# Two sets of mixer tables, with the next chunk's angles and scaling spread between the present blocks

## What was changed

`pim`, `vj_a`, `vj_b`, `pre` and `za` get two sets, chosen by the chunk's parity. VectorE takes over the reduction of the "a" angles from GpSimd. The work for the next chunk stands between the blocks of the present one: "p" angles after the first block, "a" angles after the second, scaling of "j" and "p" after the third, scaling of "a" after the fourth. ScalarE does the "p" sines ahead of the "a" sines. To make room, `step_sc`, `inv2` and `w_sq` move into `vt1`'s memory, which is unused at that time.

```diff
-        pim = sb("pim", [P, HC, NI])
-        vj_a = sb("vj_a", [P, HC, NJ])
-        vj_b = sb("vj_b", [P, HC, NJ])
+        pim = sb("pim", [P, 2, HC, NI])
+        vj_a = sb("vj_a", [P, 2, HC, NJ])
+        vj_b = sb("vj_b", [P, 2, HC, NJ])
...
+        step_sc, inv2, w_sq = gt[:, 6:10, :], gt[:, 10, :], gt[:, 11, :]
+
+        pre = [ctx.enter_context(nc.psum_tensor(f"pre{i}", [P, HC, NI], F32)) for i in range(2)]
+        za = [ctx.enter_context(nc.psum_tensor(f"za{i}", [P, NB, 2, HB * NA], F32)) for i in range(2)]
...
                 if n % NB == 0 and n + NB < NBLK:
                     angles(n // NB + 1, "j")
-                    angles(n // NB + 1, "a")
...
                 move_out(first, 0)
                 if more:
-                    trigonometry(chunk + 1, "a")
+                    trigonometry(chunk + 1, "p")
                 move_out(first, 1)
                 if more:
-                    trigonometry(chunk + 1, "p")
+                    trigonometry(chunk + 1, "a")
...
                 if name == "j":
-                    if chunk:
-                        dve.wait_ge(vt1_ready, NB * chunk)
-                        dve.wait_ge(w_ready, NB * chunk)
-                        dve.wait_ge(vt2_ready, TT * NB * chunk)
+                    if chunk >= 2:
+                        dve.wait_ge(vt1_ready, NB * (chunk - 1))
+                        dve.wait_ge(w_ready, NB * (chunk - 1))
+                        dve.wait_ge(vt2_ready, TT * NB * (chunk - 1))
...
             step_factors()
+            for name in GROUPS:
+                scale_tables(0, name)
             for chunk in range(NCH):
-                for name in GROUPS:
-                    scale_tables(chunk, name)
-                for i in range(NB):
-                    products(chunk * NB + i)
-                    if i == 1 and chunk + 1 < NCH:
-                        reduce_angles(chunk + 1, "p")
+                more = chunk + 1 < NCH
+                products(chunk * NB)
+                if more:
+                    reduce_angles(chunk + 1, "p")
+                products(chunk * NB + 1)
+                if more:
+                    reduce_angles(chunk + 1, "a")
+                products(chunk * NB + 2)
+                if more:
+                    scale_tables(chunk + 1, "j")
+                    scale_tables(chunk + 1, "p")
+                products(chunk * NB + 3)
+                if more:
+                    scale_tables(chunk + 1, "a")
```

More of the change, by code:

```diff
@@ L116, in token_mixer @@
         z_tmp = sb("z_tmp", [P, 2, HC, NA])
-        step_sc = sb("step_sc", [P, 4, SEQ])
         g_re = sb("g_re", [P, SEQ])
         g_im = sb("g_im", [P, SEQ])
-        inv2 = sb("inv2", [P, SEQ])
-        w_sq = sb("w_sq", [P, SEQ])
         wts = sb("wts", [P, 2, 2 * HB, BATCH * NA])
@@ L130, in token_mixer @@
         gt = scratch.rearrange("q (k s) -> q k s", s=SEQ)
-        pre = ctx.enter_context(nc.psum_tensor("pre", [P, HC, NI], F32))
-        za = ctx.enter_context(nc.psum_tensor("za", [P, NB, 2, HB * NA], F32))
+        step_sc, inv2, w_sq = gt[:, 6:10, :], gt[:, 10, :], gt[:, 11, :]
+        pre = [ctx.enter_context(nc.psum_tensor(f"pre{i}", [P, HC, NI], F32)) for i in range(2)]
+        za = [ctx.enter_context(nc.psum_tensor(f"za{i}", [P, NB, 2, HB * NA], F32)) for i in range(2)]
         ypsum = [ctx.enter_context(nc.psum_tensor(f"ypsum{i}", [P, HE // 2, NV], F32)) for i in range(2)]
@@ L230, in _ @@
                         vt2[:, n % 2, t * HE:(t + 1) * HE].rearrange("q h (i j) -> q h i j", i=NI),
-                        pim[:, h:h + HE, :].unsqueeze(3).to_broadcast([P, HE, NI, NJ]),
-                        vj_b[:, h:h + HE, :].unsqueeze(2).to_broadcast([P, HE, NI, NJ]),
+                        pim[:, n // NB % 2, h:h + HE, :].unsqueeze(3).to_broadcast([P, HE, NI, NJ]),
+                        vj_b[:, n // NB % 2, h:h + HE, :].unsqueeze(2).to_broadcast([P, HE, NI, NJ]),
                         ALU.mult).then_inc(vt2_ready, 1)
@@ L379, in step_factors @@
                 g = [gt[:, k, :] for k in range(6)]
[L380 to L383, removed]
+                link(dve.tensor_tensor(inv2, wr, wr, ALU.mult))
+                link(dve.tensor_tensor(w_sq, wi, wi, ALU.mult))
+                link(dve.tensor_tensor(inv2, inv2, w_sq, ALU.add))
+                link(dve.reciprocal(w_sq, inv2))
                 dve.tensor_scalar(inv2[lo], w_sq[lo], 2.0, None, ALU.mult)
@@ L398, in step_factors @@
                 link(dve.scalar_tensor_tensor(out=g[5], in0=g[5], scalar=-1.0, in1=g[3], op0=ALU.mult, op1=ALU.subtract))
-                dve.tensor_tensor(g_re[:], g[4], inv2[:], ALU.mult)
-                link(dve.tensor_tensor(g_im[:], g[5], inv2[:], ALU.mult))
+                dve.tensor_tensor(g_re[:], g[4], inv2, ALU.mult)
+                link(dve.tensor_tensor(g_im[:], g[5], inv2, ALU.mult))
             def scale_tables(chunk, name):
+                b = chunk % 2
                 ta, tb, m = group(tab_a, name), group(tab_b, name), group(mag, name)
@@ L406, in scale_tables @@
                 if name == "j":
-                    if chunk:
-                        dve.wait_ge(vt1_ready, NB * chunk)
-                        dve.wait_ge(w_ready, NB * chunk)
-                        dve.wait_ge(vt2_ready, TT * NB * chunk)
-                    dve.tensor_tensor(vj_a[:], ta, m, ALU.mult)
-                    dve.tensor_tensor(vj_b[:], tb, m, ALU.mult).then_inc(scaled, 1)
+                    if chunk >= 2:
+                        dve.wait_ge(vt1_ready, NB * (chunk - 1))
+                        dve.wait_ge(w_ready, NB * (chunk - 1))
+                        dve.wait_ge(vt2_ready, TT * NB * (chunk - 1))
+                    dve.tensor_tensor(vj_a[:, b], ta, m, ALU.mult)
+                    dve.tensor_tensor(vj_b[:, b], tb, m, ALU.mult).then_inc(scaled, 1)
                 elif name == "p":
-                    dve.tensor_tensor(pre[:], ta, m, ALU.mult)
-                    dve.tensor_tensor(pim[:], tb, m, ALU.mult).then_inc(scaled, 1)
+                    dve.tensor_tensor(pre[b][:], ta, m, ALU.mult)
+                    dve.tensor_tensor(pim[:, b], tb, m, ALU.mult).then_inc(scaled, 1)
                 else:
@@ L419, in scale_tables @@
                     gi = g_im[:, hs].unsqueeze(2).to_broadcast([P, HC, NA])
-                    z = [za[:, :, r, :].rearrange("q b (h a) -> q b h a", a=NA) for r in range(2)]
+                    z = [za[b][:, :, r, :].rearrange("q b (h a) -> q b h a", a=NA) for r in range(2)]
                     blocks = [v.rearrange("q (b h) a -> q b h a", b=NB) for v in (ta, tb, gr, gi, z_tmp[:, 0], z_tmp[:, 1])]
@@ L433, in products @@
             def products(n):
-                b = n % 2
+                b, c = n % 2, n // NB % 2
                 h0 = n % NB * HB
@@ L439, in products @@
                     vt1[:, b].rearrange("q h (i j) -> q h i j", i=NI),
-                    pre[:, h0:h0 + HB, :].unsqueeze(3).to_broadcast([P, HB, NI, NJ]),
-                    vj_a[:, h0:h0 + HB, :].unsqueeze(2).to_broadcast([P, HB, NI, NJ]),
+                    pre[c][:, h0:h0 + HB, :].unsqueeze(3).to_broadcast([P, HB, NI, NJ]),
+                    vj_a[:, c, h0:h0 + HB, :].unsqueeze(2).to_broadcast([P, HB, NI, NJ]),
                     ALU.mult).then_inc(vt1_ready, 1)
@@ L446, in products @@
                     cbuf[:, n % CSLOTS].unsqueeze(3).to_broadcast([P, 2 * HB, BATCH, NA]),
-                    za[:, n % NB].rearrange("q r (h a) -> q (r h) a", a=NA).unsqueeze(2).to_broadcast([P, 2 * HB, BATCH, NA]),
+                    za[c][:, n % NB].rearrange("q r (h a) -> q (r h) a", a=NA).unsqueeze(2).to_broadcast([P, 2 * HB, BATCH, NA]),
                     ALU.mult).then_inc(w_ready, 1)
```

## The program it belongs to

```python
def _L0_tok_ref(C, log_dt, log_w_real, w_imag, L):        # H, N, L = 256, 64, 512
    dt = jnp.exp(log_dt)
    Cc = C[..., 0] + 1j * C[..., 1]                        # (16, 256, 64)
    w = -jnp.exp(log_w_real) + 1j * w_imag
    dtA = w * dt[:, None]
    K = dtA[:, :, None] * jnp.arange(L)
    Cm = Cc * (jnp.exp(dtA) - 1.0) / w
    K = jnp.einsum('chn,hnl->chl', Cm, jnp.exp(K))
    return 2 * K.real

h = _L0_tok_ref(x, L0_tok_log_dt, L0_tok_log_w_real, L0_tok_w_imag, 512)
h = h + attention(layernorm(h))
h = h + feed_forward(layernorm(h))
```

## The kernel as it stood

| what | us |
|---|---|
| median of three runs | 1840.28 (1838.75 to 1840.31) |
| the profiled execution's own time; its span | 1842.6; 1840.8 |
| first products of the four chunks start at | 35.09, 72.46, 109.83, 148.36 |
| scaling of the first chunk, with GpSimd idle | 28.45 to 34.95 |
| VectorE, one `vt1` or `wts` of a block, from start to start | 2.2 |
| VectorE, the "p" angles of the second chunk | 43.89 to 47.58 |
| VectorE, the "a" angles of the first chunk | 18.13 to 19.34 |
| GpSimd, the "j" angles of the second chunk | 38.91 to 42.76 |
| TensorE, the last three blocks of the first chunk | 51.56 to 72.74 |
| TensorE idle before the second chunk's first block | 4.25, released by VectorE `wts` |

### Its profile

The page is one execution under the profiler, slowest core; times in us unless marked ns, Lnnn a source line. Parts: engine busy times, 40 slices in busy tenths (PEclk is TensorE's granted clock), DMA queues, the critical chain, the costliest instruction groups (busy, mean ns, idle before and its releaser), DMA issues. The chain is left out here.

```text
span 1840.8 us, 31286 instructions
## 1 busy us (share of the span) xinstructions
PE 1708.5 (93%) x10912; PEld 1410.2 (77%) x10912; DVE 782.6 (43%) x2369; ACT 817.7 (44%) x2172; POOL 662.4 (36%) x897
## 2 busy tenths in 40 slices
PE   1889699999999999999999986999999999999998
PEld 1888577777877778778778765888888888888887
DVE  8776256665555655566655552111211121112111
ACT  5651265655565655566555553232323232232321
POOL 2884154444454443454544437820202020101110
PEclk9999899999999999999999997999999999999999
DMA  1342101111001111001110004310101010101010
GB/s 52 120 129 93 39 1 35 36 35 35 13 24 35 36 35 32 12 28 36 36 35 24 13 35 150 119 69 0 68 0 68 0 68 0 68 0 68 4 42 23
DMA packets 64170, 79.10 MB, mean 43 GB/s; under 512 B 4657, under 2 KB 38065, under 8 KB 64049
## 3 DMA queue, kind: packets, MB, share of 16 engines
q1 hardware_dynamic: 61888, 71.33, 11.6%
q10 hardware_dynamic: 2160, 6.23, 1.2%
HBM read 43.98 MB, written 33.55 MB: 42 GB/s over the span
## 5 line engine op out<-in xcount | busy, mean ns | idle before, releaser
L1157 DVE TENSOR_TENSOR g_lo<-g_raw,g_hi 128x512 fp32r<-128x512 f32 x128 | 98.6, 770 | 545.4 <-ACT g_hi L1149 545.4
L1146 ACT ACTIVATE g_raw<-up_bank,b 128x512 f32<-128x512 f32 x128 | 88.3, 690 | 497.5 <-PE up_bank L1177 497.5
L706 POOL TENSOR_SCALAR probs<-probs,recips 128x128 f32<-128x128 f32 (+1 forms) x512 | 211.0, 428 | 199.5 <-DVE recips L902 199.5
L786 ACT ACTIVATE probs<-probs,neg_max 128x128 f32<-128x128 f32 (+1 forms) x512 | 226.7, 446 | 13.3 <-DVE neg_max L897 12.3
L1175 PE MATMUL up_bank<-x_hi,up_hi 128*128 128x512 f32 x512 | 201.2, 393 | 13.6 <-POOL up_lo L1126 13.5
L1177 PE MATMUL up_bank<-x_hi,up_lo 128*128 128x512 f32 x512 | 202.7, 396 | 0.0
L1187 PE MATMUL out_bank<-down_hi,g_hi 128*128 128x512 f32 x512 | 202.6, 396 | 0.0
L1188 PE MATMUL out_bank<-down_lo,g_hi 128*128 128x512 f32 x512 | 202.5, 396 | 0.0
L1189 PE MATMUL out_bank<-down_hi,g_lo 128*128 128x512 f32 x512 | 202.4, 395 | 0.0
L1176 PE MATMUL up_bank<-x_lo,up_hi 128*128 128x512 f32 x512 | 200.9, 392 | 0.0
L1110 POOL TENSOR_TENSOR x_lo<-x_raw,x_hi 128x512 fp32r<-128x512 f32 x28 | 35.4, 1288 | 422.9 <-ACT x_hi L1141 422.9
(11 more groups left out here) (173 smaller groups left out, 3393.0 us busy)
## 6 DMA issues: line engine op xcount, KB each, us to landing
mixed<-ystage SPq DMA_DIRECT2D x32, 256.0 KB, 2.0
h_sb<-mixed SPq DMA_DIRECT2D x32, 256.0 KB, 4.1
h_dram<-h_sb SPq DMA_DIRECT2D x16, 512.0 KB, 2.8
x_dram<-x_t SPq DMA_DIRECT2D x16, 512.0 KB, 3.7
x_raw<-x_dram SPq DMA_DIRECT2D x32, 256.0 KB, 5.7
res<-h_dram SPq DMA_DIRECT2D x8, 1024.0 KB, 5.6
out<-res SPq DMA_DIRECT2D x32, 256.0 KB, 2.1
wraw<-weights ACTq DMA_DIRECT2D x10, 512.0 KB, 4.3
```

The costliest lines, as they stand in the source:

```text
L706: ins = pool.tensor_scalar(probs[:, n % RING, cols], probs[:, n % RING, cols], recips[:, n, t:t + 1], 1.0, ALU.mult, ALU.mult)
L786: ins = act.activation(probs[:, n % RING, cols], probs[:, n % RING, cols], ACT.Exp, bias=neg_max[:, n, t:t + 1], scale=-1.0, accum_out=sum ...
```

## Measured

Run time went up by 0.63%.

The kernel after takes 1850.72 us, the median of four runs (1849.18 to 1851.99); the kernel before, run beside it, takes 1839.51 us (1836.69 to 1840.31). The ratio is 1.0063, with a 95% interval of 1.0046 to 1.0081: slower by about 11 us. The profiled spans are 1849.9 and 1840.8 us.

What follows compares the result with a forecast made beforehand. VectorE was taken to bound each mixer chunk: 28.8 us of work plus 12.5 of waits, 41.3 us against 37.37. Three chunks losing 3 to 4 us each make about 10 us slower: 1850 us, range 1834 to 1860.

Steps and rivals of the forecast that it cites:

- By these sums alone three chunk boundaries would give back some 25 us: Mixer chunk ends: the second set of tables takes the 4.25 us TensorE gap off the path, ignoring engine exclusion.
- 1.5 us of waits in the 'p' angles, 4 in the 'a' angles, 7 in scaling.: Mixer, VectorE: estimated waits on GpSimd per chunk, 12.5 us added to 28.8 us of work; scaling means "j" and "p".
- TensorE waits for the late fourth block.: Mixer, each chunk's fourth block: TensorE is held up because VectorE's chunk becomes 41.3 us.
- Three chunks lose 3 to 4 us each: Mixer: the loss per chunk against today's 37.37 us, making the kernel about 10 us slower.
- Together 36.6 us: hardly under today's 37.37, so nearly nothing is to be gained.: Mixer chunk: GpSimd's 26.3 us plus about 10.3 us of VectorE's two-operand work, which exclude one another.
- The rival, that GpSimd's products do not hold VectorE up,: Mixer: without those waits, chunks near 30 us, kernel about 1818 us; chance of faster by over 0.2%: 0.17.
- when VectorE reads two SBUF operands: Mixer: the condition under which VectorE and GpSimd exclude one another; each scaling operation may wait 1.9 to 2.4 us.

## Looking back

### Why the prediction was right

The forecast was slower by about 10 us, 1850 us; measured were 1850.72 us against 1839.51. The main cause of the loss is that VectorE and GpSimd exclude one another where VectorE does not read from PSUM: the change moved VectorE's scaling, which but for its first instruction used to run beside an idle GpSimd, and the "a" angles into stretches where GpSimd is busy. VectorE's waits inside its instructions rose from 2.5 to 12.8 us a chunk, more than the 7.2 us of idle time that the change removed. When the four scalings of "j" and "p" were made to read one operand from PSUM, at the same places and beside the same GpSimd work, they took 0.68, 0.68, 1.22 and 1.21 us instead of 2.77, 2.44, 2.98 and 3.35, and the kernel took 1826.57 us.

- *"By these sums alone three chunk boundaries would give back some 25 us"* (VectorE's plain work 28.8 us a chunk, TensorE's 28). Part of this gain is really there: with the waits of those four scalings gone, a chunk took 34.0 us, the kernel 0.79% less than before. The rest of the sum was still eaten by waits, 5.1 us of them in the angles.
- *"1.5 us of waits in the 'p' angles, 4 in the 'a' angles, 7 in scaling."* Measured, against the same shapes beside an idle GpSimd: 4.06 − 3.14 = 0.9 us, 5.32 − 1.14 = 4.2 us and 11.54 − 3.81 = 7.7 us, together 12.8 where 12.5 were estimated. The chunk came out at 41.35 us where 41.3 had been worked out. The mechanism holds and the terms are near; that the sum agrees to 0.1 us is partly luck, as the "p" waits were put 0.6 us too high and the scaling 0.7 too low. The sum needs VectorE never to stand idle, and it did not. In the arrangements where this holds (the change, the PSUM operand, GpSimd held still, the scaling moved back) a chunk is 28.5 us and the waits: 12.8, 5.5, 9.1 and 8.8 us of waits, chunks of 41.35, 33.99, 37.58 and 37.32 us.
- *"TensorE waits for the late fourth block."* It does, 8.4 us in each of the three chunks, where before it waited about 4 us at the chunk's end. *"Three chunks lose 3 to 4 us each"*: they lost 4.0, 4.0 and 2.8. That the loss is not a matter of place alone was shown by holding GpSimd still during the scaling, with VectorE's order as in the change: the last three scalings fell to their plain durations, and the kernel took 1837.39 us. Moving the scaling behind the fourth block's products gave 1837.52 us. Each of the two is some 13 us less than the change as made, and neither is clearly faster than the kernel before, since the angles still wait 5.1 us a chunk, and a scaling that moves away from one GpSimd instruction meets the next.
- *"Together 36.6 us: hardly under today's 37.37, so nearly nothing is to be gained."* This sum, of GpSimd's work and VectorE's work that meets it, was a useful first number. The three rearrangements that leave the operands in SBUF came out at 36.4 to 37.6 us a chunk, and the only run far below it, 34.0 us, is the one that took 3.8 us of VectorE's work out of the sum. It is an estimate and not a strict bound: with the "a" angles back on GpSimd the same sum is about 37.8 us (36.6 − 1.2 + 2.4), and the chunks took 36.4 to 36.7.
- *The rival, that GpSimd's products do not hold VectorE up,* fell: `vj_b` starts at 60.34 us with nothing but those products running on GpSimd, and takes 2.44 us in place of 0.68.
- One step was put too narrowly: *"when VectorE reads two SBUF operands"*. The middle step of the "a" angles reads one SBUF operand and writes SBUF, and took 2.34 us in place of 0.29. The estimates had counted such steps, so the sum did not suffer.

The Trainium skill's page "SBUF — State Buffer", section "Who interferes with whom", says that a VectorE instruction with two SBUF inputs contends with a GpSimd instruction that reads SBUF, that `tensor_scalar` can do so too, and that whichever issues second blocks until the other is done. The trace agrees but for a small overlap: `vj_a` ended 0.55 us after the weight split it had met, and its plain duration is 0.69.

Worth noting apart from the cause: of the two parts of the change that were taken back one at a time, moving the "a" angles to VectorE cost more than placing the scaling ahead of the fourth products (18 and 13 us against the change as made). With them back on GpSimd alone, and all else as in the change, the kernel took 1832.81 us, 0.44% less than before. There they cost 2.4 us a chunk beside products that read PSUM; on VectorE they cost 1.1 us of work and 4.2 us of waits. The scaling of "j", "p" and "a" waited 7.1 to 7.5 us a chunk even then.

### What to carry to other kernels

Before work is moved so that VectorE and GpSimd run at the same time, add up the time of both engines' instructions that exclude one another: that sum, and not the longer of the two, is the first estimate of the least that the stretch takes. Here it was 36.6 us; three other orders with the operands in SBUF took 36.4 to 37.6, and the order of the change itself 41.35. An idle engine beside a busy one, as GpSimd was during the scaling, may be what lets the busy one run at its plain speed. If the overlap is still wanted, place it beside VectorE instructions that read one operand from PSUM, or move an operand there. In this kernel both took the waits away.

### What the runs showed of the hardware

- A wait of this kind is not idle time in the profile but part of the instruction's duration: VectorE's busy time rose by 33.8 us with about 3.4 us of new work. It is read by comparing durations of one shape in two places.
- It is the memory of what VectorE reads that counts here, not of what it writes: `pre` lies in PSUM, and its scaling from two SBUF operands waited like the others (2.98 us in place of 1.22), and took 1.22 us once one of the two was in PSUM.
- Neither engine keeps its turn over instructions that follow at once. `vj_b`, `pre` and `pim` had nothing between them, and each waited 1.8 to 2.1 us for one more GpSimd instruction; the pair of GpSimd's products and its weight split in turn grew by 0.9 us each. In these runs short VectorE instructions beside long GpSimd ones lost most for their work: the "a" angles, 1.1 us of work in three instructions, lost 4.2 us.
- After the idle time of 8.41 us TensorE's granted clock was lower. A window of the kernel after from the start of the fourth block shows it (the third figure from the end is the granted clock, 0.50 being the 1.2 GHz level):

```profile
73.40:77.00 3.60, 3.60 (x34) 3.60 (x36) 3.37 (x9) 0.63 (x5) 0.59 (x1) 0.50 0.00 0
```

The kernel before shows the same after its 4.25 us of idle time at the chunk's end (0.50 in the stretch from 77 to 81 us). In the first three chunks of the kernel after it costs nothing further, because VectorE, which is never idle there, sets the chunk. Behind the last wait, where TensorE runs through to the end, it costs some 2.2 us: five blocks take 37.34 us from 156.13 on, and at a granted clock of 1.00 four took 28.17 (with GpSimd held still) and three 21.18 (kernel before), so five would take 35.2. The kernel before paid 2.5 us there (four blocks in 30.66 us).
